# Half 1's self attention inside the cross attention stream, and chunk steps in two PSUM banks of their own

## The chip, the core and the metric

One Trainium2 chip, one of its cores. The kernel is one decoder layer in a single launch. The metric is device time in microseconds (us) of a whole execution, the median of several runs.

## The reference, cut to what matters

The layer takes x (1024 rows of 128) and a context of 6404 rows of 128, in fp32, with 16 heads of size 8:

```python
x = x + self_attn(layernorm(x))          # causal, 1024 queries x 1024 keys, low-rank projections
x = x + cross_attn(layernorm(x), ctx)    # 1024 queries x 6404 keys, softmax over all keys
x = x + ffn(layernorm(x))                # quantised feed-forward, 384 wide
# attention: softmax(q @ k.T / sqrt(8)) @ v, head by head, then an output projection
```

## The kernel before

**Units and groups.** The queries are in two halves of 512 rows (half 0, half 1). The 16 heads are 8 pairs, and a unit is one pair, one tile of 128 keys and one half of the queries: TensorE (PE) writes its scores into two PSUM banks (128 x 1024 values), ScalarE (ACT) takes their exponential into the tile `PR`, and every two units (a group) PE multiplies them with the values, eight small matmuls in `four_heads` (line 1393), into an accumulator bank. Self attention has 96 units (48 groups, in `SETS` = 6 sets of 16 units: sets 0 and 1 are half 0, sets 2 to 5 half 1). Cross attention has 408 groups of 51 key tiles, that is 816 units; this is the stream `XU`, whose scores rotate over the bank pairs 0-1, 2-3, 4-5, with accumulators in banks 6 and 7. In the stream most groups take their exponential on ACT (line 781); every ninth takes it on VectorE (DVE) as a polynomial in 7 passes over each unit (`powers`, lines 1077 to 1097), where `on_vector(g)` says so: `g % 9 == 2`, 41 groups, from g = 20 on.

**The prologue.** Self attention needs, ahead of a set's units, the row maxima of its scores. A loop over d = 0 to 95 on each engine (16 values of d to a set) computes them: PE makes two score blocks per d (`block_scores`, line 1352), DVE reduces each (lines 981 and 983). After a set, DVE forms the negated maxima, PE turns them (`neg_rows`), DVE copies them out (line 964) and the SP queue writes them as rows into `QQ` (`shift_rows`, line 217). The same loop carries two more things. For d below 51 it does one step of the context's chunk pipeline (`CHUNK_STEPS`: for chunk c at d = 4c the key matmul, at 4c+1 the value matmuls, at 4c+2 the turn of the next chunk, at 4c+3 the norms), with copies on ACT, splits on GpSimd (POOL) and stores of the keys to memory. From d = 22 (`LEAD`) it does self unit d - 22 and its products. And at the values of d in `HALF_STEPS` it finishes half 0 (turn the output back, project, residual, normalise, make the cross queries, bound their scores, spread them by 12 DMAs over `QQ`). After the loop 22 self units are left, then the stream begins, once the cross queries of half 0 are spread and a flag from their bound is read (`check_bound`).

**Banks and order.** Every engine executes its queue in program order. In the prologue the score blocks, the turned maxima, all chunk steps and all half steps share one ring of three banks, 0 to 2 (`RING`, `ring`, `ring_bank`): the event at place n waits until the event at place n - 3 is read out (`freed_by`). Self units use the bank pairs 3-4 and 5-6 in turn, their products bank 7. In the stream, `products_behind` writes the order of the products by hand, and the units at the places in `LATE_STEPS` carry half 1's finishing steps (from place 2 on) and the turning of the feed-forward weights.

Of the kernel before, what the change touches and what calls it, by code (L numbers as in the profile page):

```python
# [23 lines left out]
P = 128  # L24
# [20 lines left out]
SETS, PER_SET, LEAD = 6, 16, 22  # L45
# [3 lines left out]
HALF_STEPS = dict(back0=60, back1=61, attn_t=64, project=66, norm_t=71, query=73, norms=78)  # L49

LATE_STEPS = dict(back0=2, back1=5, attn_t=8, project=11, norm_t=17, query=20, norms=24, weights0=27, weights1=30, weights2=33)
# [20 lines left out]
GROUPS = 2 * 2 * 2 * KT  # L72


LAG = 2
# [3 lines left out]
def build(nc, x, ctx, wdq, wuq, wdkv, wuk, wuv, wo_s, wq, wk, wv, wo_x, wg, wu, wd,  # L79
# [6 lines left out]
    with st:  # L86
# [139 lines left out]

        def cross_group(g):

            n, at = divmod(g, 2 * KT)
            return n // 2, n % 2, at // 2, at % 2  # L230

        def on_vector(g):

            return g % 9 == 2 and 18 <= g and g + 16 < GROUPS and not 195 <= g < 204

# [20 lines left out]
        def products_behind():  # L256
# [3 lines left out]
            for n, (g, k) in enumerate(XU):  # L260
                scored += not on_vector(g)
                behind.append([])
                if n % 18 in PERIOD[1] and scored >= 2 * act + 5 or scored >= 2 * act + 8:
                    behind[n].append(act_groups[act])
                    act += 1
                if n % 18 == PERIOD[2] and vec < len(VECTOR) and PLACE[(VECTOR[vec], 0)] < n - n % 18:
                    behind[n].append(VECTOR[vec])
                    vec += 1
# [3 lines left out]
        def last_place(j):  # L272

            return max(PLACE[(g, k)] for g in range(2 * TILES * j, 2 * TILES * j + 2 * TILES) for k in range(2))
# [4 lines left out]
        CLOSES = [max(n for n, gs in enumerate(BEHIND) for g in gs if g // (2 * KT) == p) for p in range(4)]  # L279
# [46 lines left out]

        def ring_events():

            events = []
            for d in range(SETS * PER_SET):  # L330
# [8 lines left out]
        RING = ring_events()  # L339
        RING_PLACE = {event: n for n, event in enumerate(RING)}  # L340

        def reduced(*event):

            return sum(e[0] in ("block", "neg") for e in RING[:RING_PLACE[event] + 1])

        def freed_by(event):

            kind, c = event[0], event[1]
            if kind in ("block", "neg"):
                return s["m_reduced"], reduced(*event)  # L350
# [8 lines left out]
            if kind == "norm":  # L359
                return s["n_reduced"], c + 1  # L360
            if kind in ("back0", "back1"):
                return fin[0]["attn"], int(kind == "back1") + 1
            if kind == "attn_t":
                return fin[0]["attnTc"], 1
            if kind == "project":
                return fin[0]["res"], 1
            if kind == "norm_t":
                return ln[1]["copied"], 1
            if kind == "query":
                return s["xq_rem"], 1  # L370
            return s["bound_col"], 1

        def ring_bank(*event):

            return RING_PLACE[event] % 3

        def half_bank(k, h, name):
# [3 lines left out]
            return 7 if h else ring_bank(name, 0)  # L381

        def chunk_bank(kind, c):

            if c == 0 and kind in ("turn", "key", "value"):
                return 7 if kind == "key" else 6
            return ring_bank(kind, c)
# [10 lines left out]
        def _(sp):  # L398
# [89 lines left out]
            shift_rows(4)  # L488
            shift_rows(5)
# [29 lines left out]
            for j in range(3, 4 * KT // TILES):  # L519
                sp.wait_ge(s["xs_ready"], last_place(j - 3) + 1)  # L520
                load_keys(j, kx_loaded[j % 3])
                if j == 4:
                    cross_queries(1)
# [1186 lines left out]
```

## Time and profile before

| What | us |
|---|---|
| median of 3 runs (1093.25 to 1098.4) | 1094.44 |
| the profiled execution | 1087.1 |
| its span, first to last instruction | 1085.1 |
| ACT busy in the span | 826.8 |
| PE busy in the span | 933.1 |
| DVE busy in the span | 785.4 |
| mean granted clock of PE, as a share of 2.4 GHz | 0.894 |

The span has three parts: the prologue to 293.8 us, the stream to 1002.8 us, and a tail of 82.3 us. The page's line of tenths shows the first part as the one where no engine is full: ACT is at 2 to 4 tenths up to slice 10, DVE at 3 to 6, PE at 7 to 9 with a clock that wavers between its two levels. From there to slice 37 PE and ACT stand at 9 tenths, DVE too from slice 16 on.

### The profile page before, as it was taken

The numbers are of one execution on the slowest core, as the hardware profiler recorded it, in microseconds if no ns is written. First come the engines' busy times: TensorE is split into PE (matmuls) and PEld (weight loads), VectorE is DVE, ScalarE is ACT, GpSimd is POOL, SyncE is SP. The second block draws the span as 40 slices with busy tenths as digits, with TensorE's granted clock in tenths as the row PEclk, the third lists the DMA queues.
The fourth block names the chain that finished last, engine by engine and source line by source line (L and its number), as shares of the span: only waits on it lengthen the run. The fifth ranks groups of instructions, "written<-read, shape, count | busy, mean of one in ns | idle before, by whom it ended". The sixth has DMA issues, their size and how long they took to land.

```text
span 1085.1 us, 16156 instructions
## 1 busy us (share of the span) xinstructions
PE 933.1 (86%) x6285; PEld 232.3 (21%) x6285; DVE 785.4 (72%) x1167; ACT 826.8 (76%) x945; POOL 84.9 (8%) x102
## 2 busy tenths in 40 slices
PE   7767788889798999999999988999999999999623
PEld 3323332212221111111111111111111111111302
DVE  6343346557224899999999964899999999992587
ACT  4424344245697999999999998999999999999140
POOL 5444332010010000000000000000000000000100
PEclk9756775658999999999999999999999999999766
DMA  3621212010013111111101111011111111110000
GB/s 88 177 77 51 75 31 55 2 36 9 2 38 52 33 28 29 30 28 29 33 25 34 30 29 29 24 34 28 29 30 34 28 29 34 28 25 1 0 0 20
DMA packets 54170, 37.77 MB, mean 35 GB/s; under 512 B 10428, under 2 KB 52864, under 8 KB 54080
## 3 DMA queue, kind: packets, MB, share of 16 engines
q1 hardware_dynamic: 51384, 31.60, 11.7%
q0 software_dynamic: 1632, 4.92, 1.7%
q8 instruction: 53, 0.87, 0.3%
q10 hardware_dynamic: 1072, 0.15, 0.1%
q14 instruction: 29, 0.24, 0.1%
HBM read 28.71 MB, written 7.87 MB: 34 GB/s over the span
## 4 chain that ended last, share of the span: by engine, by line
DVE 43%; PE 40%; issue 8%; ACT 7%; POOL 1%; DMA 0%; SPq 0%; POOLq 0%; DVEq 0%; ACTq 0%
PE ps L1393 17%; DVE YB L1088 8%; DVE KS L1091 8%; DVE KS L1094 8%; PE ps L1604 8%; DVE YB L1097 5%; ACT PR L781 5%; DVE KS L1077 4%; PE ps L1352 3%; DVE mx L983 2%; PE ps L1382 2%; PE ps L1278 2%; PE ps L1269 2%; DVE ps L981 1%; PE ps L1385 1%
## 5 line engine op out<-in xcount | busy, mean ns | idle before, releaser
L781 ACT ACTIVATE PR<-ps 128x1024 f32<-128x1024 f32 x734 | 682.9, 1086 | 28.4 <-PE ps L1604 27.1
L1393 PE MATMUL ps<-PR,VC 128*18 128x512 f32 x2936 | 389.0, 602 | 0.5 <-ACT PR L781 0.5
L1604 PE MATMUL ps<-QQ,KX 50*128 50x512 bf16 x1632 | 284.5, 387 | 38.4 <-DVE KS L1077 10.7
L1604 PEld LDWEIGHTS ps<-QQ,KX 50*128 50x128 bf16 x1632 | 71.8, 93 | 449.6 <-ACT PR L781 365.6
L1077 DVE TENSOR_SCALAR KS<-ps 128x1024 int32<-128x1024 f32 x82 | 100.0, 1220 | 33.1 <-PE ps L1604 33.0
L741 ACT ACTIVATE PR<-ps 128x1024 f32<-128x1024 f32 (+3 forms) x96 | 76.5, 811 | 52.6 <-PE ps L1385 32.8
L1088 DVE SCALAR_TENSOR_TENSOR YB<-KS 128x1024 f32<-128x1024 f32 x82 | 96.8, 1221 | 24.7 <-PE ps L1393 24.7
L981 DVE CUSTOM_DVE_ANT_0 ps<-ps,cmask 128x512 f32<-128x512 f32 (+3 forms) x128 | 60.5, 513 | 73.3 <-PE ps L1352 73.2
L1091 DVE SCALAR_TENSOR_TENSOR KS<-YB 128x1024 f32<-128x1024 f32 x82 | 96.5, 1217 | 0.0
L1094 DVE SCALAR_TENSOR_TENSOR KS<-KS,YB 128x1024 f32<-128x1024 f32 x82 | 96.4, 1217 | 0.0
L1097 DVE SCALAR_TENSOR_TENSOR YB<-KS 128x1024 f32<-128x1024 f32 x82 | 96.4, 1216 | 0.0
L983 DVE TENSOR_REDUCE mx<-ps 128x1 f32<-128x512 f32 x64 | 41.2, 685 | 47.8 <-PE ps L1352 47.8
L1393 PEld LDWEIGHTS ps<-PR,VC 128*18 128x18 f32 x2936 | 49.4, 96 | 109.5 <-issue 102.0
L584 POOL TENSOR_SCALAR veps<-moments 128x4 f32<-128x4 f32 x4 | 1.0, 252 | 790.7 <-DVE moments L823 790.7
L1352 PE MATMUL ps<-KS,QQ 48*128 48x512 bf16 (+1 forms) x192 | 48.9, 433 | 8.6 <-DVE mx L983 3.4
L1393 PE MATMUL ps<-PR,VS 128*18 128x512 f32 (+3 forms) x384 | 52.6, 633 | 0.9 <-DVE OT L970 0.9
L1083 DVE TENSOR_SCALAR KS<-KS 128x1024 int32<-128x1024 int32 x82 | 52.8, 685 | 0.0
L1080 DVE TENSOR_SCALAR KS<-KS 128x1024 int32<-128x1024 int32 x82 | 52.7, 684 | 0.0
L669 ACT ACTIVATE cpart<-ps 128x512 bf16<-128x512 f32 (+1 forms) x13 | 7.5, 580 | 51.9 <-PE ps L1269 31.0
L1382 PE MATMUL ps<-QQ,KS 50*128 50x512 bf16 (+3 forms) x192 | 43.3, 422 | 2.4 <-ACT PR L741 1.6
L1269 PE MATMUL ps<-CT,w_k 128*128 128x512 f32 (+1 forms) x26 | 21.4, 919 | 26.8 <-DVE kmax L891 26.8
L1393 PE MATMUL ps<-YB,VC 128*18 128x512 f32 x328 | 43.7, 605 | 0.0
(166 smaller groups left out, 544.4 us busy)
## 6 DMA issues: line engine op xcount, KB each, us to landing
KX<-ctx_k_parts SPq DMA_DIRECT2D x128, 72.0 KB
KX<-ctx_k_parts SPq DMA_DIRECT2D x128, 48.0 KB
ctx_k_parts<-cpart POOLq DMA_DIRECT2D x24, 192.0 KB, 3.1
C<-in_ctx SPq DMA_DIRECT2D x12, 256.0 KB, 4.4
KX<-ctx_k_parts SPq DMA_DIRECT2D x128, 24.0 KB
QQ<-q_parts SPq DMA_DIRECT2D x36, 64.0 KB
q_parts<-part SPq DMA_DIRECT2D x4, 384.0 KB, 2.8
self_k_parts<-kpart SPq DMA_DIRECT2D x4, 192.0 KB, 3.2
```

Of the source, the lines that this page charges most:

```text
L741: act.activation(PR[:, u % 8, :, lo:HALF], ps[:, b:b + 2, lo:HALF], ACT.Exp).then_inc(s["self_exp"], 1)
L781: act.activation(PR[:, (2 * ring + k) % 8, :, :], ps[:, b:b + 2, :], ACT.Exp, bias=BIAS0, scale=NATURAL).then_inc(s["x_exp"], 1)
L981: dve.tensor_tensor_reduce(ps[:, at, 0:n], ps[:, at, 0:n], cmask[:, HALF - n:HALF], 1.0, -3.0e38, ALU.add, ALU.max, dst).then_inc(s["m_red ...
L1077: dve.tensor_scalar(VB[k].bitcast(i32), ps[:, b:b + 2, :], BITS0, 0.0, ALU.add, ALU.max).then_inc(s["v_bits"], 1)
L1088: dve.scalar_tensor_tensor(YB[:, k], GB[k], C0, GB[k], ALU.add, ALU.mult).then_inc(s["v_step"], 1)
L1091: dve.scalar_tensor_tensor(GB[k], YB[:, k], C1, YB[:, k], ALU.add, ALU.mult).then_inc(s["v_step"], 1)
L1094: dve.scalar_tensor_tensor(GB[k], GB[k], C2, YB[:, k], ALU.add, ALU.mult).then_inc(s["v_step"], 1)
L1097: dve.scalar_tensor_tensor(YB[:, k], GB[k], C3, VB[k], ALU.add, ALU.mult).then_inc(s["v_exp"], 1)
L1352: mm(ps[:, at, 0:n], QQ[term_rows(slot), qt // 4, i, qt % 4 * P:qt % 4 * P + P], KS[term_rows(slot), i, HALF * high:HALF * high + n], star ...
L1382: last = mm(ps[:, b + a, lo:HALF], KS[head_rows(a), p, kt * P:kt * P + P], QQ[head_rows(a), qb, p, lo:HALF], start=True, stop=not diag)
L1393: last = mm(ps[32 * c:32 * c + 18, bank, lo:HALF], window, rows[c // 2][:, c % 2, lo:HALF], start=start and e == 0, stop=bool(stop and e = ...
L1604: last = mm(ps[:, b + a, :], KX[head_rows(a), j % 3, 2 * e + k, at:at + P], QQ[head_rows(a), qb, 4 * hb + 2 * e + k, :], start=True, stop= ...
```

## The change

- The prologue's loop is 80 long (`PRE` = 5 sets), and only the 32 units of half 0 follow in it (`PRE_UNITS`, `LEAD` = 24). They use one bank pair, 3-4, and unit u waits for the exponential of unit u - 1.
- Half 1's 32 self groups stand in the stream, after the first 102 cross groups (`SELF_FIRST` to `SELF_LAST`), as units like the others, on ACT alone, with four more accumulator changes (`accumulator`, `clear`, `close`). The stream has 440 groups.
- The maxima of set 5 and two turns of maxima are made in the stream: one event behind every fourth unit from place 3 to 135 (`LATER`, 34 events), all through bank 7.
- The maxima have the ring of three banks to themselves. Chunk steps alternate between banks 5 and 6, each waiting for the chunk step two before (`chunk_ring`); half 0's finishing steps have banks 3 and 4.
- `HALF_STEPS` lie closer (59 to 72, were 60 to 78). `LATE_STEPS` come after the self groups (place 268 + 10 on).
- No group goes to DVE before cross group 128. 29 are left of 41.
- On SP, the last two `shift_rows` and the cross queries of half 1 move to after loads 4, 15 and 22 of the stream's keys.

```diff
-SETS, PER_SET, LEAD = 6, 16, 22
+SETS, PER_SET, LEAD = 6, 16, 24
+PRE, PRE_UNITS = 5, 32
-HALF_STEPS = dict(back0=60, back1=61, attn_t=64, project=66, norm_t=71, query=73, norms=78)
+HALF_STEPS = dict(back0=59, back1=60, attn_t=62, project=64, norm_t=67, query=69, norms=72)
-LATE_STEPS = dict(back0=2, back1=5, attn_t=8, project=11, norm_t=17, query=20, norms=24, weights0=27, ...
+LATE_STEPS = dict(back0=10, back1=13, attn_t=16, project=19, norm_t=25, query=28, norms=32, weights0=35, ...
-GROUPS = 2 * 2 * 2 * KT
+SELF_FIRST, SELF_GROUPS = 2 * KT, 32
+SELF_LAST = SELF_FIRST + SELF_GROUPS
+HALF_1 = 2 * 2 * KT + SELF_GROUPS
+GROUPS = 2 * 2 * 2 * KT + SELF_GROUPS
...
         def on_vector(g):
-            return g % 9 == 2 and 18 <= g and g + 16 < GROUPS and not 195 <= g < 204
+            c = cross_index(g)
+            return g >= SELF_LAST and c % 9 == 2 and 126 <= c and g + 16 < GROUPS and not 195 <= c < 204
...
+                if n < 2 * SELF_LAST + 48:
+                    place = n % 2 == 0 and scored >= 2 * act + 5
+                else:
+                    place = at in PERIOD[1] and scored >= 2 * act + 5 or scored >= 2 * act + 8
...
         def ring_events():
             events = []
-            for d in range(SETS * PER_SET):
+            for d in range(PRE * PER_SET):
                 events += [("block", d, 0), ("block", d, 1)]
                 if d >= PER_SET and d % PER_SET == 2:
                     events.append(("neg", d // PER_SET - 1))
-                if step_behind(d):
-                    events.append(step_behind(d))
-                events += [(name, 0) for name, at in HALF_STEPS.items() if at == d]
-            return events + [("neg", SETS - 1)]
+            return events
+        def pass_events():
+            events = [("neg", PRE - 1)]
+            for x_ in range(PRE, SETS):
+                events += [("block", d, slot) for d in range(PER_SET * x_, PER_SET * x_ + PER_SET) for slot in range(2)]
+                events.append(("neg", x_))
+            return events
+        def later_behind(n):
+            return LATER[(n - 3) // 4] if n >= 3 and n % 4 == 3 and (n - 3) // 4 < len(LATER) else None
+        def chunk_bank(kind, c):
+            if c == 0 and kind in ("turn", "key", "value"):
+                return 5 if kind == "key" else 6
+            return 5 + CHUNK_PLACE[(kind, c)] % 2
...
+            def chunk_ring(*event):
+                at = CHUNK_PLACE[event]
+                if at < 2:
+                    pe.wait_ge(*((s["k_full"], 1), (s["v_copied"], 1))[at])
+                else:
+                    pe.wait_ge(*chunk_freed_by(*CHUNK_STEPS[at - 2]))
+                return chunk_bank(*event)
...
             def self_scores(u):
-                if u >= 2:
-                    pe.wait_ge(s["self_exp"], u - 1)
+                if u:
+                    pe.wait_ge(s["self_exp"], u)
...
             def cross_scores(n, g, k):
+                if (g, k) == (SELF_FIRST, 0):
+                    pe.wait_ge(s["neg_rows"], 16 * 2 * SPARTS * SETS)
...
+                if is_self(g):
+                    unit_scores(g - SELF_FIRST + PRE_UNITS // 2, k, b).then_inc(s["xs_ready"], 1)
+                    return
...
+                if later_behind(n):
+                    event = later_behind(n)
+                    if event[0] == "neg":
+                        neg_rows(event[1])
+                    else:
+                        block_scores(event[1], event[2])
```

## Rows read from the trace of the kernel before

**Rows 1.** Stages, in us: busy (x instructions) of each engine, PEclk, DMA share, GB/s.
```profile
35.45:67.82 32.37, 21.27 (x82) 9.39 (x82) 14.12 (x55) 10.84 (x19) 14.28 (x16) 0.71 0.57 139
67.82:91.83 24.01, 16.59 (x56) 7.66 (x57) 9.39 (x35) 7.68 (x12) 9.09 (x10) 0.50 0.23 69
91.83:167.67 75.84, 59.73 (x323) 24.78 (x324) 31.51 (x95) 32.85 (x54) 27.80 (x31) 0.75 0.19 52
167.67:191.71 24.04, 22.80 (x120) 5.79 (x120) 13.71 (x37) 10.36 (x17) 3.23 (x5) 0.50 0.21 51
191.71:243.30 51.59, 42.81 (x213) 11.52 (x211) 28.38 (x89) 20.21 (x24) 3.93 (x5) 0.60 0.08 18
243.30:293.81 50.51, 41.99 (x324) 10.83 (x322) 26.51 (x71) 29.96 (x38) 0.00 (x0) 0.89 0.05 7
293.81:341.04 47.23, 41.37 (x265) 10.26 (x265) 8.38 (x29) 39.23 (x44) 3.93 (x5) 0.89 0.23 45
341.04:523.07 182.03, 173.45 (x1296) 33.70 (x1298) 167.82 (x170) 178.64 (x194) 0.00 (x0) 1.00 0.11 30
523.07:1002.80 479.73, 454.32 (x3384) 87.37 (x3376) 405.53 (x409) 466.43 (x503) 0.00 (x0) 1.00 0.11 28
1002.80:1085.10 82.30, 34.56 (x147) 19.77 (x143) 58.28 (x111) 15.02 (x15) 5.21 (x9) 0.70 0.02 7
```

**Rows 2.** Page, costliest groups: busy, mean ns of one | idle before, its releaser.
```profile
L781 ACT ACTIVATE PR<-ps 128x1024 f32<-128x1024 f32 x734 | 682.9, 1086 | 28.4 <-PE ps L1604 27.1
...
L1077 DVE TENSOR_SCALAR KS<-ps 128x1024 int32<-128x1024 f32 x82 | 100.0, 1220 | 33.1 <-PE ps L1604 33.0
...
L1352 PE MATMUL ps<-KS,QQ 48*128 48x512 bf16 (+1 forms) x192 | 48.9, 433 | 8.6 <-DVE mx L983 3.4
```

**Rows 3.** Waits, 50 to 170 us: waiter <- engine waited for: us, times, longest.
```profile
PE ps L1269 <- DVE kmax L891: 22.5, 10, 2.7
```

**Rows 4.** Timeline, one chunk: start us, us, engine, line, out<-in, [idle before <-releaser].
```profile
56.32 1.81 PE L1269 MATMUL ps<-CT,w_k 128*128 128x512 f32 x2 [2.13 <-DVE kmax L891]
...
59.40 2.05 PE L1278 MATMUL ps<-w_v,CT 128*128 128x128 f32 x8 [0.83 <-ACT YB L670]
...
60.45 1.03 POOL L570 TENSOR_TENSOR YB<-cpart 128x512 bf16<-128x512 bf16 x1
...
64.11 0.58 PE L1286 MATMUL ps<-YB,headsum 128*128 128x512 bf16 x1 [0.56 <-ACT CT L658]
```

**Rows 5.** Timeline of the SP queue, the loads of chunks 4 to 6.
```profile
51.58 1.51 SPq L405 DMA_DIRECT2D C<-in_ctx  x3
```

**Rows 6.** All chunk loads (line 405), from issue to landing.
```profile
DMA to landing us min/median/max: 2.6/4.4/7.5
```

**Rows 7.** Timeline of the SP queue, the cross queries of half 0.
```profile
233.11 0.40 SPq L464 DMA_DIRECT2D q_parts<-part  x1
235.72 8.29 SPq L210 DMA_DIRECT2D QQ<-q_parts  x12
```

**Rows 8.** Timeline of PE, last groups of self attention and first of the stream.
```profile
282.13 0.39 PE L1382 MATMUL ps<-QQ,KS 50*128 50x512 bf16 x2
...
284.24 0.34 PE L1382 MATMUL ps<-QQ,KS 50*128 50x384 bf16 x2
...
286.24 0.28 PE L1382 MATMUL ps<-QQ,KS 50*128 50x256 bf16 x2
...
288.09 0.23 PE L1382 MATMUL ps<-QQ,KS 50*128 50x128 bf16 x2
...
293.81 0.82 PE L1604 MATMUL ps<-QQ,KX 50*128 50x512 bf16 x6 [3.48 <-issue]
```

**Rows 9.** Timeline of ACT, 12 self units of 1024 columns.
```profile
275.16 11.19 ACT L741 ACTIVATE PR<-ps 128x1024 f32<-128x1024 f32 x12 [1.49 <-PE ps L1382]
```

**Rows 10.** Timeline of ACT, 21 cross units without a stop.
```profile
632.07 19.36 ACT L781 ACTIVATE PR<-ps 128x1024 f32<-128x1024 f32 x21 [0.18 <-PE ps L1604]
```

**Rows 11.** Timeline of ACT, its longest idle time in the late steps.
```profile
330.82 1.02 ACT L781 ACTIVATE PR<-ps 128x1024 f32<-128x1024 f32 x1 [3.58 <-PE ps L1604]
```

More of the change, by code:

```diff
@@ L272, in last_place @@
         def last_place(j):
-            return max(PLACE[(g, k)] for g in range(2 * TILES * j, 2 * TILES * j + 2 * TILES) for k in range(2))
+            lo = 2 * TILES * j + (SELF_GROUPS if 2 * TILES * j >= SELF_FIRST else 0)
+            return max(PLACE[(g, k)] for g in range(lo, lo + 2 * TILES) for k in range(2))
         XU = cross_units()
@@ L278, in build @@
         BEHIND = products_behind()
-        CLOSES = [max(n for n, gs in enumerate(BEHIND) for g in gs if g // (2 * KT) == p) for p in range(4)]
+        CLOSES = [max(n for n, gs in enumerate(BEHIND) for g in gs if accumulator(g) == a) for a in range(6)]
         def set_pairs(x):
@@ L380, in half_bank @@
                 return 2 * h + (name in ("back1", "project"))
[L381 to L387, printed above, removed]
+            if h:
+                return 6
+            return 4 if name in ("back1", "project", "query") else 3
         def slow_done(qb):
@@ L754, in _ @@
             chunk_values(0)
-            for d in range(SETS * PER_SET):
+            for d in range(PRE * PER_SET):
                 if d % 4 == 1 and d // 4 + 1 < SPREAD_PAIRS:
@@ L1113, in _ @@
                 powers(j, g)
-            for n in range(left, 4):
-                pass_out(n)
+            for a in range(left, 6):
+                pass_out(a)
             for h in range(2):
@@ L1257, in chunk_turn @@
                 pe.wait_ge(ctx_loaded[b], 16 * (c // 4 + 1) if c < NCH else 16 * (c // 4) + 32)
-                bank = ring("turn", c) if c else 6
+                bank = chunk_ring("turn", c) if c else 6
                 for t in range(0, n, P):
@@ L1267, in chunk_key @@
                 pe.wait_ge(s["ctxT_ready"], c + 1)
-                bank = ring("key", c) if c else 7
+                bank = chunk_ring("key", c) if c else 5
                 mm(ps[:, bank, 0:n], w_k[:], CT[:, c % 2, 0:n], start=True, stop=True).then_inc(s["k_ready"], 1)
@@ L1274, in chunk_value @@
                 pe.wait_ge(s["ctxT_ready"], c + 1)
-                bank = ring("value", c) if c else 6
+                bank = chunk_ring("value", c) if c else 6
                 for t in range(0, n, P):
@@ L1419, in back @@
                     pe.wait_ge(s["self_out"], 2)
-                    ring(f"back{a}", 0)
+                    pe.wait_ge(s["self_exp"], PRE_UNITS)
                 elif k == 0:
@@ L1499, in _ @@
             pe.wait_ge(s["mask_loaded"], 32)
-            for d in range(SETS * PER_SET):
+            for d in range(PRE * PER_SET):
                 if d == 4 * SPREAD_PAIRS:
@@ L1619, in vector_products @@
                 pe.wait_ge(s["v_exp"], 2 * j + 2)
-                four_heads(VC[:, t], hb, e, [YB[:, k] for k in range(2)], 0, 6 + hb).then_inc(s["v_pv"], 1)
+                four_heads(VC[:, t], hb, e, [YB[:, k] for k in range(2)], 0, 6 + accumulator(g) % 2).then_inc(s["v_pv"], 1)
             cleared = closed = 0
@@ L1625, in _ @@
                 for done in BEHIND[n]:
-                    if done // (2 * KT) == cleared:
+                    if accumulator(done) == cleared:
                         clear(cleared)
```

288 lines of the change are left out of this document (141 added, 147 removed).

## The prediction

> **What bounds the kernel now.** I read the profile by stages first, since its averages mix three regimes [rows 1]. In the stream (341.04 to 523.07 us) ACT is busy 178.6 of 182.0 us, PE 173.5 and DVE 167.8: ACT ends last, the other two have 5 to 8% to spare. In the prologue (35.45 to 293.81 us) nobody is full: DVE is near 50%, ACT between 30 and 60%, PE at 66 to 95% with a granted clock of 0.50 to 0.89. So the prologue is made of waits and of a slow clock, and the stream of ACT's work. Next I asked what sets the pitch of each. The page's groups give the sizes: 734 exponentials on ACT, 82 units (41 groups) on DVE, 192 score blocks of the maxima at 48.9 us of PE together, 0.25 us each [rows 2]. The waits show what the key matmul of a chunk waits for: ten times 2.25 us for DVE's reading of the last chunk's norms [rows 3], and the timeline of one chunk shows two smaller waits, 0.83 and 0.56 us, of the same kind [rows 4].
>
> **The change, part by part: the stream.** Its last part, from group 128 of cross attention on, is the same in both kernels (same groups on DVE, same places), 479.7 us, and so is the tail, 82.3 us [rows 1]. What stands ahead of it changes. Before, 20 groups with half 1's late steps took 47.2 us and the next 108 took 182.0 us, 1.685 a group: together 229.3 us [rows 1]. Afterwards all 128 run on ACT alone. An unbroken run of ACT gives 19.36 / 21 = 0.922 us a unit [rows 10], 1.844 a group, 236.0 us for 128. The late steps cost 47.2 - 20 x 1.844 = 10.3 us beyond that pitch, 3.58 of it in one wait [rows 11]; their distances to each other are kept, so I keep the 10.3. To this come 32 self groups. A full unit takes 11.19 / 12 = 0.93 us of ACT [rows 9], and in a set of eight groups the last four lie on the diagonal: PE needs 2.11, 2.00 and 1.85 us for three of them by their starts at full clock, with the mask's matmuls [rows 8]. I take 4 x 1.865 + 2.11 + 2.00 + 1.85 = 13.4 for seven groups and nearly nothing for the eighth, since the products issued beside the diagonal in those rows belong to larger groups: 13.5 us a set, 54.0 for four. The stream's head is then 236.0 + 10.3 + 54.0 = 300.3 us, **71.0 more** than before.
>
> The 34 events of maxima among the units are hidden if PE has room: it is busy 173.45 / 108 = 1.61 us a group [rows 1], so two groups and one block take 3.21 + 0.25 = 3.5 us against ACT's 3.69. DVE has nothing else there. The cover is thin: the most they can cost is their whole time, 34 x 0.25 = 9 us, the least nothing; I take 1.5, near the low end because PE's sum is still below ACT's. The four new accumulator changes wait for things done tens of us before. SP's moved transfers keep their distance: keys are loaded two blocks ahead, 2 x 11 us, and the cross queries of half 1 hold the queue for 2.6 + 8.3 us [rows 7].
>
> **The prologue, chunk phase.** With the chunk steps in two banks, a key's bank is freed by the turn before it, so the 2.25 us per chunk go, and most of the 0.83 and 0.56. What is late next? First the chain inside a chunk: from the key matmul (56.32) over two ACT copies to the end of POOL's second step (60.45 + 1.03) are 5.2 us [rows 4]; with the norms (0.6) and the next blocks no chunk is shorter than 6.4 us. Then PE's own work: 21.27 us for three chunks, 16.59 for the next two, 59.73 for the next six, which carry 24 self units [rows 1]. PE's work is the longer one. In steps: key 1 starts 2 us earlier, at 33.5. Three chunks of 7.3 would bring key 4 to 55.4, but the data of chunk 4 is asked for by SP at 51.58, as now, since SP is busy spreading until then [rows 5], and lands 4.4 us later [rows 6]; after its turn, the norms and two blocks key 4 starts at 58.7 (now 67.82). Two chunks of PE work less two self units (16.6 - 1.2) bring key 6 to 74.1 (now 91.83). Six chunks of PE work, plus 2 us because one bank pair lets a unit wait for the last exponential (bounds 0, and 24 x 0.5 = 12 us), bring key 12 to 136 (now 167.67). The stretch to the first half step, 24.0 us now at half clock, has four units fewer and one d less: 20.6. So half 0's finishing begins at **156.6**, now 191.71.
>
> **The prologue, end.** Twenty d are left (60 to 79). Now they take 51.6 us: PE 42.8, DVE 28.4, with all of DVE's finishing work in it [rows 1]. The ten self groups that PE carries there (1.85 to 2.1 us at full clock [rows 8], about 3 at the clock of 0.60) go to the stream, so DVE's 28.4 is the floor; where PE does a finishing step with nothing else queued I add 7.6 us. The loop would end 36 us after 156.6. But the cross queries may end later: their store is issued 41.4 us after the first half step now (233.11 - 191.71); by the same steps at the new pace I estimate 27. The store takes 2.6 us and the 12 spreads 8.3 [rows 7]; for their landing the nearest row is the smallest of the loads, 2.6 [rows 6]. That is 40.5 us: the spread ends the prologue, and behind it stand the 3.5 us that PE spends before the first score in any case [rows 8]. First score at 156.6 + 44.0 = 200.6, now 293.8: **93.2 less**.
>
> **The sum.** 93.2 - 71.0 - 1.5 = 20.7 us less. Against the profiled execution that is a span of 1085.1 - 20.7 = 1064.4 and an execution of 1066.4 (2.0 lie outside the span). The median of the runs is 7.3 above the profiled execution; against it I forecast 1094.4 - 20.7 = **1074**. The two large terms almost cancel, so an error of a tenth in either is 7 to 9 us: the forecast's own range is 1060 to 1088.
>
> **Rival 1, slower: the chunk phase keeps its pace.** The ring's wait is removed, but PE then waits at the next thing: the load of chunk 4, the norms' input from POOL, ScalarE's single bank pair for self units. For it: POOL and ACT form a chain per chunk, and SP asks for data late [rows 4, 5]. Against it: the chain is 5.2 us in a period of 11 to 13. If the phase takes as long as now, half 0's finishing begins at about 186 instead of 156.6, the first score is at 230, 64 us less, and the kernel comes to 1094.4 + 72.5 - 64 = 1103. The point from which it decides is a first score at 221.
>
> **Rival 2: PE becomes the bound of the stream's head.** If the units that ACT alone serves run at PE's disturbed pace, 182.03 / 192 = 0.948 a unit (192 of the 216 units from 341.04 to 523.07 us are ACT's [rows 1]), the head's 256 cross units take 6.7 us more, and the maxima cost their full 9: 1074 + 6.7 + 7.5 = 1088.
>
> **Rival 3, slower: the clock.** Between 67.82 and 91.83 us PE was busy 16.6 of 24.0 us and was granted 1.2 GHz throughout (0.50); with self units from 91.83 on it had 0.75 [rows 1]. If the new phase, with less work per d at its end and a gap before the stream, is granted 1.2 GHz all through, the 59.7 us of six chunks become 59.7 x 0.75 / 0.50 = 90, 30 more: 1104. The Trainium skill (TensorE: Matmul & The Clock Gate, section "HAM oscillation — how this bites in real kernels") says that idle gaps between bursts of matmuls throw the clock back to its lower level. By that rule the trace agrees for the stretch at 0.50, which has a gap of 2 us in each chunk; but the change closes those gaps, so I give it little.
>
> **Rival 4, better: the gaps were what held the clock down.** If PE gets 2.4 GHz in chunks 4 and 5 too, their 15.4 us become 6.4 x 2 = 12.8, and six chunks at a clock of 0.9 take 52 instead of 62: 12 us more gained, 1062; with a loop end at the floor, 1057.
>
> **How the numbers follow.** Forecast (1060 to 1088) 0.52; rival 1 0.15; rival 2 0.12; rival 3 0.06; rival 4 0.15. The range has to leave out no more than 2 in 10: 1056 to 1098 takes in half of rivals 1 and 3 together at the upper end and most of rival 4 at the lower. A measurement of this kernel can tell 0.5%, 5.5 us, from no change. Faster by more: forecast 0.51, rival 4 0.15, a third of rival 2 0.04: 0.70. Within: 0.11, from rival 2 and the nearer half of rival 1. Slower: 0.19.
>
> **What would show it.** In the profile of the changed kernel: no wait of the key matmuls for the norms' reduction; keys 6 and 12 near 74 and 136; the first cross score near 201, behind the spread's landing; 0.92 us a unit in the stream's head with the maxima among them; the first DVE exponential 300 us after the first score; 480 us from there to the stream's end. It would be wrong if the chunk phase waits for loads or stores, if PE's clock falls, or if ACT is idle among the self groups.

## The result and the profile after

| What | us |
|---|---|
| before, median of 4 runs beside it (1083.38 to 1098.4) | 1093.85 |
| after, median of 4 runs (1049.79 to 1055.09) | 1052.22 |
| ratio, with its 95% interval | 0.9633 [0.956, 0.9707] |
| after, the profiled execution and its span | 1052.0, 1050.2 |
| forecast | 1074 (1056 to 1098) |

The kernel is 3.7% faster. The sign is as forecast; the gain is twice the 20.7 us of the sum, and the time lies 4 us below the range. Ratios here and below leave out a kernel's slow runs, those over 1.5% above its fastest, so they can differ from the quotient of the medians by up to 1%. The table of stages of the kernel after, same columns as [rows 1], cut at the first chunk's key matmul, keys 4, 6 and 12, the first half step, the first cross score, the ends of the cross groups, of the self groups and of the stretch without DVE, and the stream's end:

```profile
34.57:60.38 25.81, 17.81 (x83) 8.61 (x81) 13.31 (x51) 10.79 (x19) 14.15 (x15) 0.76 0.69 174
60.38:72.08 11.70, 9.78 (x50) 4.80 (x48) 9.43 (x39) 5.65 (x10) 9.42 (x11) 0.90 0.40 106
72.08:123.52 51.44, 45.45 (x325) 19.58 (x323) 30.52 (x92) 33.52 (x54) 28.60 (x31) 1.00 0.30 82
123.52:146.47 22.95, 18.82 (x108) 5.67 (x106) 16.35 (x42) 5.33 (x13) 4.69 (x8) 0.59 0.27 66
146.47:188.89 42.42, 24.25 (x70) 8.49 (x71) 29.41 (x100) 2.42 (x4) 3.93 (x5) 0.50 0.15 29
188.89:377.00 188.11, 179.09 (x1255) 34.42 (x1255) 27.28 (x62) 186.70 (x205) 0.00 (x0) 0.98 0.10 26
377.00:431.50 54.50, 53.02 (x452) 13.88 (x452) 1.38 (x2) 49.99 (x66) 0.00 (x0) 1.00 0.02 6
431.50:487.53 56.03, 50.20 (x350) 12.00 (x342) 9.08 (x30) 49.48 (x57) 3.94 (x5) 0.94 0.20 43
487.53:967.90 480.37, 453.83 (x3378) 87.41 (x3378) 405.71 (x408) 467.37 (x504) 0.00 (x0) 1.00 0.11 28
967.90:1050.20 82.30, 34.58 (x150) 19.77 (x143) 58.30 (x111) 15.02 (x15) 5.23 (x9) 0.70 0.02 7
```

Read it against [rows 1] in three steps. Key 12 starts at 123.52 instead of 167.67: 44.2 us less. From there to the first cross score it takes 65.4 us instead of 126.1: 60.8 less. The head of the stream, up to the part that both kernels share, takes 298.6 us instead of 229.3: 69.3 more. With 0.7 us in the rest the spans differ by 34.9 us, 1085.1 against 1050.2. The medians above differ by 41.6, seven more, because the four runs of the kernel before lay high: in later runs beside each other (experiment 8) the two kernels have medians of 1085.4 and 1050.5, again 34.9 apart. So the gain is 35 to 42 us.

What stands out is the third row. In six chunks PE is busy 45.45 us at a granted clock of 1.00, where it was busy 59.73 at 0.75 before [rows 1]. Multiplied out, 59.73 x 0.75 = 44.8: it is the same work. The clock made the difference in busy time, and my sum had carried the 59.7 over.

What is late in the first chunks now, on PE's timeline of the kernel after:

```profile
58.03 1.12 PE L1320 MATMUL ps<-ident,C 128*128 128x128 f32 x4 [6.57 <-DMA C<-in_ctx]
...
60.38 2.07 PE L1328 MATMUL ps<-CT,w_k 128*128 128x512 f32 x2
...
188.89 1.46 PE L1645 MATMUL ps<-QQ,KX 50*128 50x512 bf16 x6 [9.11 <-issue]
```

The turn of chunk 4 waits 6.57 us for its load, as the prediction said; the load is issued at 52.18 instead of 51.58 us and takes 5.9 us, not 4.4, to arrive. And ahead of the first cross score PE stands idle for 9.1 us, where it was 3.48 [rows 8]. The head of the stream, on ACT's timeline:

```profile
194.99 182.61 ACT L813 ACTIVATE PR<-ps 128x1024 f32<-128x1024 f32 x199 [0.76 <-PE ps L1645]
...
390.66 11.49 ACT L811 ACTIVATE PR<-ps 128x256 f32<-128x256 f32 x14 [0.66 <-PE ps L1433]
402.62 0.87 ACT L811 ACTIVATE PR<-ps 128x512 f32<-128x512 f32 x2 [0.47 <-PE ps L1433]
404.15 11.49 ACT L811 ACTIVATE PR<-ps 128x256 f32<-128x256 f32 x14 [0.66 <-PE ps L1433]
```

199 cross units run without a stop at 182.61 / 199 = 0.918 us, with all 34 events of the maxima behind their units: they cost nothing. A set of self units takes 404.15 - 390.66 = 13.49 us (forecast 13.5).

### The profile page after: what moved, and what is told of

Its sections match the earlier page's. It is cut to its first block, busy times and chain, and to the rows that moved or that the text cites. A ratio compares the mean times of both kernels' runs of the same rounds, so it can differ in the third digit from the quotient of the medians.

```text
span 1050.2 us, 15988 instructions
## 1 busy us (share of the span) xinstructions
PE 912.7 (87%) x6289; PEld 227.6 (22%) x6289; DVE 620.6 (59%) x999; ACT 842.0 (80%) x969; POOL 85.1 (8%) x102
## 4 chain that ended last, share of the span: by engine, by line
DVE 31%; PE 27%; ACT 24%; issue 11%; SPq 3%; DMA 2%; POOL 1%; POOLq 0%; ACTq 0%; DVEq 0%
ACT PR L813 20%; PE ps L1453 12%; PE ps L1645 6%; DVE YB L1143 6%; DVE KS L1149 5%; DVE KS L1146 5%; DVE YB L1152 4%; DVE KS L1132 3%; SPq L215 2%; ACT PR L811 2%; PE ps L1430 1%; PE ps L1410 1%; DVE mx L1013 1%; PE ps L1433 1%; PE ps L1337 1%
## 5 line engine op out<-in xcount | busy, mean ns | idle before, releaser
L813 ACT ACTIVATE PR<-ps 128x1024 f32<-128x1024 f32 x758 | 702.7, 1240 | 38.5 <-PE ps L1645 37.5
L1453 PE MATMUL ps<-PR,VC 128*18 128x512 f32 x3032 | 402.3, 603 | 0.5 <-ACT PR L813 0.5
L1132 DVE TENSOR_SCALAR KS<-ps 128x1024 int32<-128x1024 f32 x58 | 70.9, 1222 | 31.0 <-PE ps L1645 30.8
L1143 DVE SCALAR_TENSOR_TENSOR YB<-KS 128x1024 f32<-128x1024 f32 x58 | 68.5, 1222 | 17.0 <-PE ps L1453 17.0
L1149 DVE SCALAR_TENSOR_TENSOR KS<-KS,YB 128x1024 f32<-128x1024 f32 x58 | 68.3, 1219 | 0.0
L1146 DVE SCALAR_TENSOR_TENSOR KS<-YB 128x1024 f32<-128x1024 f32 x58 | 68.3, 1219 | 0.0
L1152 DVE SCALAR_TENSOR_TENSOR YB<-KS 128x1024 f32<-128x1024 f32 x58 | 68.3, 1219 | 0.0
L811 ACT ACTIVATE PR<-ps 128x1024 f32<-128x1024 f32 (+3 forms) x64 | 50.4, 1007 | 4.5 <-PE ps L1433 4.5
L1290 PE MATMUL ps<-zeros 128*128 128x512 bf16 x38 | 13.1, 517 | 35.0 <-DVE col L1183 33.8
L1430 PE MATMUL ps<-QQ,KS 50*128 50x512 bf16 (+3 forms) x192 | 32.7, 339 | 5.5 <-ACT PR L770 3.6
L1138 DVE TENSOR_SCALAR KS<-KS 128x1024 int32<-128x1024 int32 x58 | 37.4, 687 | 0.0
L1135 DVE TENSOR_SCALAR KS<-KS 128x1024 int32<-128x1024 int32 x58 | 37.3, 685 | 0.0
```

The source lines that it names most:

```text
L811: act.activation(PR[:, at, :, lo:HALF], ps[:, b:b + 2, lo:HALF], ACT.Exp).then_inc(s["x_exp"], 1)
L813: act.activation(PR[:, at, :, :], ps[:, b:b + 2, :], ACT.Exp, bias=BIAS0, scale=NATURAL).then_inc(s["x_exp"], 1)
L1132: dve.tensor_scalar(VB[k].bitcast(i32), ps[:, b:b + 2, :], BITS0, 0.0, ALU.add, ALU.max).then_inc(s["v_bits"], 1)
L1143: dve.scalar_tensor_tensor(YB[:, k], GB[k], C0, GB[k], ALU.add, ALU.mult).then_inc(s["v_step"], 1)
L1146: dve.scalar_tensor_tensor(GB[k], YB[:, k], C1, YB[:, k], ALU.add, ALU.mult).then_inc(s["v_step"], 1)
L1149: dve.scalar_tensor_tensor(GB[k], GB[k], C2, YB[:, k], ALU.add, ALU.mult).then_inc(s["v_step"], 1)
```

## The experiments

Two theories for the chunk phase stood at the start. **A**: the wait for the norms was worth its own length and, through the clock, about as much again. **B**: the banks did it all by removing waits, and the clock is only a reading beside it: with the wait put back it stays at 1.00, and filling the wait changes nothing.

**1 and 2. The old wait put back, alone and with PE kept busy in it.** In the changed kernel, ahead of each key matmul of chunk c; the second kernel has the same wait with six zeros matmuls of 512 columns ahead of it:

```diff
                 bank = chunk_ring("key", c) if c else 5
+                if c:
+                    keep_warm(6, bank)          # second kernel only
+                    pe.wait_ge(s["n_reduced"], c)
```

> The changed kernel, with the one wait put back that the ring of three banks made before: each chunk's key matmuls wait until VectorE has read the norms of the chunk before. Theory A (idle time and clock): the wait of about 2.1 us returns at 12 keys, 25 us, less the 6.7 us of waits at the value matmuls that it takes over; and because of these gaps TensorE's granted clock between key 6 and key 12 falls from 1.00 to 0.8 or less, which costs another 10 to 15 us. Key 12 near 150 to 158 us (123.5 in the changed kernel), time 1052 + 30 to 35. Theory B (idle time alone; the clock has another cause, such as fewer stops for self attention): the clock stays at 1.00, key 12 near 142, time 1052 + 19.

> As e1_key_waits, but TensorE spends the wait on six matmuls of zeros (512 columns, bf16) into the key's own free bank, about 1.3 us at the upper clock, before the same wait. Theory A: the gap is filled, the clock stays at 1.00, and only the wait itself is paid: key 12 near 142, time 1052 + 17 to 22, some 12 us below e1_key_waits. Theory B: the zeros change nothing, the time is that of e1_key_waits within 3 us.

With the wait alone: 1075.98 us (1070.32 to 1078.54, 10 runs), ratio to before 0.9909 [0.9863, 0.9956]. With zeros in it: 1066.88 us (1062.09 to 1069.86, 4 runs), 0.9858 [0.975, 0.9966]. The stretch from key 4 to key 6 and the one from key 6 to key 12, with the wait alone:

```profile
64.18:81.88 17.70, 13.56 (x48) 7.00 (x49) 9.22 (x35) 5.64 (x10) 8.39 (x10) 0.67 0.38 102
81.88:152.91 71.03, 54.87 (x324) 23.76 (x324) 31.46 (x95) 33.74 (x54) 28.61 (x32) 0.83 0.21 55
```

and with the same wait, filled (the first row starts in the zeros ahead of key 4, whose own matmul is at 61.40):

```profile
59.00:76.67 17.67, 14.61 (x66) 6.42 (x64) 11.47 (x44) 5.64 (x10) 11.52 (x13) 0.90 0.39 104
76.67:138.47 61.80, 54.16 (x360) 22.63 (x360) 31.47 (x95) 33.73 (x54) 27.70 (x30) 1.00 0.24 62
```

The first waits for the norms' reduction as the kernel before did [rows 3] (its waits, 60 to 150 us):

```profile
PE ps L1330 <- DVE kmax L924: 17.7, 8, 2.7
```

and so does the second, behind its zeros (its timeline of PE):

```profile
85.19 1.47 PE L1290 MATMUL ps<-zeros 128*128 128x512 bf16 x6
87.29 1.12 PE L1331 MATMUL ps<-CT,w_k 128*128 128x512 f32 x2 [0.64 <-DVE kmax L924]
```

Yet there key 12 starts at 138.5 instead of 152.9, the granted clock being 1.00 instead of 0.83, although the kernel with zeros does more work. So of the 29.4 us between the changed kernel's key 12 (123.5) and that with the wait (152.9), 15.0 are left when the wait is filled, and 14.4 go with the clock that falls when it is not: 9.2 between keys 6 and 12, 5.2 ahead of key 6. Three profiled executions with the changed kernel's chunk steps and loads have key 12 at 123.5, 125.1 (experiment 8) and 126.8 (experiment 6), so 14.4 us stand well clear of their scatter. Theory A holds; B would have had a clock of 1.00 and key 12 near 142 in both. A's sizes were too large: it had 142 for the second kernel's key 12, and times of 1082 to 1087 and 1069 to 1074. The medians differ by 9.1 us in the same direction, and the second kernel was profiled in the fastest of its four runs, 4.8 us below its median; the ratio intervals overlap. The separation rests on the two traces and on the ranges of the runs, which do not touch. Of the 44.2 us at key 12 this one wait, with its clock, gives back 29.4; the other 14.8 no run takes apart.

The Trainium skill (TensorE: Matmul & The Clock Gate, section "HAM oscillation — how this bites in real kernels") says that idle gaps between bursts of matmuls bring the clock down to its lower level. In direction the traces agree: 2 us of idleness in each chunk, 0.83; the same place filled, 1.00. But the gaps of the section's own example are longer than these, and here gaps of 2.0 to 2.7 us were enough.

**3. The two banks alone, on the kernel before.** Chunk steps in banks 5 and 6 with the changed kernel's `chunk_ring`, self units in the pair 3-4 alone, self attention, maxima and stream as before:

```diff
-                bank = ring("key", c) if c else 7
+                bank = chunk_ring("key", c) if c else 5      # turn, value, norm, values likewise
...
-                b = 3 + 2 * (u % 2)
+                b = 3
```

> The kernel before with one part of the change: the chunk steps in banks 5 and 6 by themselves, self units in the single pair 3-4, the pair's query spreads in bank 7; all self units and all maxima stay in the prologue. Theory A: this part carries the chunk phase's gain, key 12 at 124 to 130 instead of 167.7, about 40 us; the single pair then takes back some 0.3 to 0.5 us for each of the 22 units that stand alone at the end and the 45 beside the late maxima, 10 to 20 us; time 1094 - 20 to 30 = 1064 to 1074. Rival (the chunk phase became short because half 1's self units left its neighbourhood): key 12 stays above 150, time above 1085.

1063.3 us (1058.23 to 1065.89, 4 runs), ratio 0.9814 [0.9703, 0.9924]. PE's stages up to key 12 and from there to the first cross score:

```profile
74.05:124.13 50.08, 45.29 (x326) 19.58 (x324) 30.41 (x92) 33.46 (x55) 28.36 (x31) 1.00 0.30 82
124.13:268.11 143.98, 110.73 (x652) 28.92 (x651) 72.76 (x205) 61.41 (x79) 8.65 (x13) 0.70 0.09 20
```

Key 12 is at 124.1, as in the changed kernel: the new banks bring the 44 us without any unit being moved. But the first cross score is at 268.1, so 17.9 us are lost again behind key 12: 144.0 us where the kernel before needs 126.1.

```profile
167.67:293.81 126.14, 107.61 (x650) 28.13 (x652) 68.60 (x197) 60.53 (x79) 7.16 (x10) 0.70 0.10 20
```

The granted clock is 0.70 in both, and PE's busy time differs by only 3.1 us; what grew is its idle time, from 18.5 to 33.3 us. There a unit waits for the exponential before it, since one pair of banks is left.

**4. No DVE groups in the head, on the kernel before.** `on_vector` gives groups only from 126 on; nothing else changes.

```diff
-            return g % 9 == 2 and 18 <= g and ...
+            return g % 9 == 2 and 126 <= g and ...
```

> The kernel before, with no group on VectorE ahead of group 126, that is 29 groups on VectorE instead of 41, as in the changed kernel. It prices the work that comes back to ScalarE by itself. Theory A: ScalarE sets the pitch, 1.844 us a group in place of 1.685 for 108 groups: + 17.2 us, time 1094 + 17 = 1111. Rival (TensorE sets the pitch of the stream already): + 0 to 5.

1103.85 us (1097.91 to 1114.26, 4 runs), ratio 1.0222 [1.0099, 1.0346]. In its trace the stream, from the first cross score (286.3) to the last (1010.5), is 18.7 us longer than before. That is the price of taking DVE out of the head, and 128 groups on ACT alone (236.0 us by the prediction's sum plus 10.3 for the late steps, against 229.3) said 17.0. The rival, at most 5 us, is out, though the times scatter too much to give the size: by the medians the difference is 12.8 us, by the ratio 24. In the source the reason why DVE stays out of the changed kernel's head is plain, though no run tested it: DVE's polynomial keeps its passes in the buffer `KS`, which holds the keys of self attention until that is over.

**5. The loads of chunks 4 and 5 ahead of the second spreading on SP**, in the changed kernel:

```diff
+            load_chunk(4)
+            load_chunk(5)
             spread_parts(1)
...
-            for c in range(4, 7):
-                load_chunk(c)
+            load_chunk(6)
```

> The changed kernel with the loads of chunks 4 and 5 put on SP ahead of the spreading of half 1's parts instead of behind it. Theory: after the change the next thing that is late in the chunk phase is the data of chunk 4; PE waits 6.57 us for it at turn 4. The wait should go, key 4 should start at about 54 to 55 us instead of 60.4, key 12 and the first cross score each 5 to 6 us earlier (about 118 and 183.5), and the time be about 1047 us against 1052. Rival: the half's parts, now spread later, become late in the norms or blocks, or the loads land no earlier because SP's earlier DMAs fill the engines: key 12 stays at 123 and the time at 1052. A second rival: the wait only moves to chunks 6 or 7, whose loads keep their place; then key 6 gains and key 12 does not.

1047.7 us (1044.78 to 1054.51, 6 runs), ratio 0.9678 [0.963, 0.9726]. On PE's timeline key 4 now starts 5.5 us earlier, key 6 3.4 and the first cross score 7.2:

```profile
54.93 1.45 PE L1329 MATMUL ps<-CT,w_k 128*128 128x512 f32 x2
...
68.73 1.12 PE L1329 MATMUL ps<-CT,w_k 128*128 128x512 f32 x2
...
119.48 0.71 PE L1329 MATMUL ps<-CT,w_k 128*128 128x260 f32 x2
...
181.68 1.46 PE L1646 MATMUL ps<-QQ,KX 50*128 50x512 bf16 x6 [9.39 <-issue]
```

The load was the bound there. Its 5.5 us are 4.0 at key 12, since keys 4 to 6 ran at a granted clock of 0.63, against 0.90 in the kernel after. Of the 7.2 us at the first score, 3.2 are not the loads': they lie behind key 12, where the kernel after took 65.4 us at a clock of 0.53, this one 62.2 at 0.62, and the changed kernel too, profiled again (experiment 8), 62.3:

```profile
125.13:187.41 62.28, 38.03 (x175) 13.64 (x174) 45.51 (x141) 7.75 (x17) 8.62 (x13) 0.62 0.20 44
```

Of the kernel's time some 3 to 5 us follow, within what the medians scatter.

**6. The twelve spreads of the cross queries issued by two queues**, in the changed kernel: the six of slot 0 by SP, the six of slot 1 by ScalarE's queue.

> The changed kernel with half of the twelve small DMAs that spread half 0's cross queries issued by ScalarE's queue instead of SP's. Theory: the prologue ends with the store and these twelve DMAs (8.3 us of issue on SP from 174.6 us, then their landing), behind which PE stands 9.1 us; six on each queue should be out by about 179, and the first cross score should start 3 to 4 us earlier, at 185 to 186, the time be about 1048 to 1049 us. Rival: the last of them is not what PE waits for (the self blocks of the last sets, or its own 3.5 us of register work, end as late): no change in the first score, 1052.

1054.06 us (1050.35 to 1057.08, 6 runs), ratio 0.973 [0.9688, 0.9772]: no gain. SP's issue takes 4.16 us in place of 8.29 and PE waits as long as before:

```profile
171.91 0.40 SPq L492 DMA_DIRECT2D q_parts<-part  x1
174.53 4.16 SPq L215 DMA_DIRECT2D QQ<-q_parts  x6
```

```profile
188.71 1.46 PE L1647 MATMUL ps<-QQ,KX 50*128 50x512 bf16 x6 [9.11 <-issue]
```

So it is not the issue. The view of the DMAs from 165 to 192 us, in GB/s by slices of 0.675 us, of the kernel after

```profile
GB/s 0 0 0 0 0 0 0 0 0 0 0 96 346 141 0 0 53 53 150 68 80 79 80 82 73 70 87 71 82 70 70 9 0 0 0 0 0 24 0 0
```

and of this one

```profile
GB/s 0 0 0 0 0 0 0 0 0 0 0 121 355 106 0 0 93 108 83 83 77 74 71 82 82 77 71 74 80 82 50 0 0 0 0 0 24 0 0 0
```

show the store and then the transfers of the spread, 0.79 MB at 70 to 80 GB/s, which run for some 10 us, until 185 to 186 us, with one queue or with two. That left two candidates: the transfers, or PE's own steps for the bound's flag.

**7. Half of the spread first.** In the kernel of experiment 5: pairs 0 to 3, which the first 102 cross groups read, in twelve DMAs of 32 KB (six on SP, six on ScalarE's queue); pairs 4 to 7 behind them on SP, waited for only before the self groups.

```diff
-                fill_queries(sp, 1, xq_spread[h], h)
+                if h == 0:
+                    fill_queries(sp, 1, xq_spread[0], 0, slice(0, 4), (0,))
+                    fill_queries(sp, 1, s["lines_spread"], 0, slice(4, 8))
...
+            fill_queries(act, 1, xq_spread[0], 0, slice(0, 4), (1,))
...
                 if (g, k) == (SELF_FIRST, 0):
+                    pe.wait_ge(s["lines_spread"], 32 + 192)
```

> The changed kernel with the early loads (1047.7 us), where half 0's cross queries are spread in two portions: pairs 0 to 3, which the first 102 cross groups read, in 12 DMAs of 32 KB, six on SP and six on ScalarE's queue; pairs 4 to 7 in 12 more behind them on SP, waited for only before the self attention in the stream. Theory, from the run with the issue split over two queues, which gained nothing: the first cross score waits for the transfers themselves, 0.79 MB that move at some 75 GB/s until about 7 us after SP's last issue began to matter; half the bytes ahead of it end some 5 us earlier, the first score comes 4 to 5 us earlier (from 181.7 to about 177) and the time to 1043. Rival: the first score stands behind something else than the spread (PE's own steps for the bound's flag, 9.1 us of them): no change in either.

1039.28 us (1036.31 to 1041.96, 6 runs), ratio 0.9553 [0.9498, 0.9609]. The SP queue and PE of this kernel:

```profile
169.04 0.39 SPq L494 DMA_DIRECT2D q_parts<-part  x1
171.67 6.59 SPq L215 DMA_DIRECT2D QQ<-q_parts  x18
```

```profile
176.46 0.29 PE L1417 MATMUL ps<-KS,QQ 48*128 48x128 bf16 x1 [0.51 <-DVE mx L1020]
178.84 1.46 PE L1655 MATMUL ps<-QQ,KX 50*128 50x512 bf16 x6 [2.10 <-issue]
```

The first score stands 9.8 us behind the store's issue, in experiment 5 it was 17.1 (164.59 to 181.68); what is left ahead of it are PE's last block and 2.1 us of its own. The transfers of the spread ended the prologue. But fewer bytes ahead of the score are not the only difference. In slices of 1.08 us from 150 us on,

```profile
GB/s 0 0 0 0 0 0 0 0 0 3 18 2 0 0 0 0 0 0 0 335 39 76 124 116 143 105 107 86 23 0 0 16 0 0 0 0 0 0 0 136
```

the 24 smaller transfers move the same 0.79 MB at 76 to 143 GB/s, within 9 us, where the twelve larger ones had 70 to 80. How much of the gain is the smaller share and how much the higher rate no run separates. All six runs lie below the fastest of the changed kernel's ten (1049.12). The start of the store is 4.5 us later than in experiment 5 here, which nothing in the edit explains; the granted clock behind key 12 is 0.53 against 0.62.

**8. Two pairs of banks behind the chunk phase, self attention unmoved.** The kernel of experiment 3, but self units from the 31st on use pairs 3-4 and 5-6 in turn, as the chunk steps are over by then:

```diff
+TWO_PAIRS = 30
-                b = 3
+                b = 3 + 2 * (u % 2) if u >= TWO_PAIRS else 3
...
                 if u:
-                    pe.wait_ge(s["self_exp"], u)
+                    pe.wait_ge(s["self_exp"], u - 1 if u > TWO_PAIRS else u)
```

> The kernel before, with half 1's self attention left in the prologue, the chunk steps in two banks of their own (as in the run with two banks alone: first cross score at 268.1 us, 1063.3 us), and the self units from the 31st on, once the chunk steps are over, in two pairs of banks again. Theory: of the 43.5 us that two banks gain at key 12, some 18 are lost behind it because the self units there have one pair of banks, so that each waits for the exponential before it; with two pairs they come back: first cross score at about 250 us, and about 1045 to 1048 us, below the changed kernel without moving any self attention. Rival: what is lost behind key 12 is due to the granted clock (0.70 there) and to the order of the loop, not to the banks: first score 264 to 268 and 1060 to 1063.

1042.72 us (1031.52 to 1049.58, 6 runs), ratio 0.9606 [0.9546, 0.9667]. The first cross score is at 247.45, key 12 at 123.28: 124.2 us between them, not 144.0. The lost 18 us are back (2 more go with a clock of 0.77 instead of 0.70). I then ran the changed kernel and this one side by side:

> The changed kernel itself, beside the next one on one chip. Its head of the stream takes 298.6 us against 229.3 before, and its first cross score comes at 188.9 us; the kernel with two banks and two pairs but self attention unmoved has its first score at 247.5 and a head of 229.3. So moving half 1's self attention and its maxima takes 58.6 us off the prologue and puts 69.3 on the stream. Theory: the move loses 10.7 us against leaving them where they were, once the chunk steps have their two banks; this kernel's median is 1050 to 1054 and that of the other 9 to 12 us lower. Rival: the difference seen between two calls was drift of the chips, and both agree within 3 us.

> The kernel before with the chunk steps in two banks and two pairs of banks for the self units from the 31st on (self attention unmoved), beside the changed kernel on one chip. Theory: 1040 to 1043, 9 to 12 us below the changed kernel. Rival: within 3 us of it.

The changed kernel gave 1050.49 us (1049.12 to 1056.26, 6 runs), ratio 0.9714 [0.9671, 0.9758]; the unmoved one 1047.7 (1032.44 to 1051.45, 7 runs), 0.9683 [0.9641, 0.9726]. The 9 to 12 us I expected are not there; 2.8 us lie within the scatter, and the rival holds. The unmoved kernel scatters over 19 us, and three profiled executions show why: two of it, and that of experiment 9 below, whose code behind key 12 is the same. From key 12 to the first score, in experiment 8, in its repetition (which was profiled in its fastest run), and in experiment 9:

```profile
123.28:247.45 124.17, 101.18 (x653) 26.49 (x652) 72.32 (x205) 60.11 (x79) 8.67 (x13) 0.77 0.10 23
```

```profile
125.61:238.21 112.60, 89.03 (x651) 25.61 (x651) 72.19 (x205) 59.74 (x79) 8.68 (x13) 0.89 0.11 25
```

```profile
117.51:248.67 131.16, 109.47 (x652) 28.12 (x651) 72.40 (x205) 60.60 (x79) 8.66 (x13) 0.69 0.10 22
```

DVE's and ACT's busy times agree within 1 us; PE's differ by 20, but times the clock they are 77.9, 79.2 and 75.5. The same work takes 113 to 131 us of time by the clock it happens to get.

**9. Experiment 8 with the early loads of experiment 5.**

> The previous kernel (two banks for the chunk steps, two pairs of banks later, self attention unmoved) with the loads of chunks 4 and 5 ahead of the spreading of half 1's parts. Theory: 5 to 6 us less than without them, at key 4, key 12 and the first score alike. Rival: no gain, as in the changed kernel if the loads are no bound there.

1040.77 us (1036.84 to 1045.89, 6 runs), ratio 0.9609 [0.9565, 0.9653]. Key 12 is 5.8 us earlier (117.51), the first score 1.2 us later (248.67): the third row above shows that the lower clock has taken the gain back in the profiled execution. The 5 to 6 us expected at the end are neither shown nor excluded.

**10 and 11. Zeros to raise the clock in the late prologue.** If the clock costs up to 18 us there, can it be bought? In experiment 9's kernel one zeros matmul ahead of each self unit from the 31st on and of one block of each pair from d = 44 on (I counted 102; they are 118, of which 113 stand behind key 12), and in experiment 5's kernel one ahead of each of the last 72 blocks. The edit of the second:

```diff
                 at = ring("block", d, slot)
+                if 44 <= d < PRE * PER_SET:
+                    keep_warm(1, at)
```

> The fastest kernel so far (two banks for the chunk steps, two pairs of banks behind them, early loads, self attention unmoved; 1040.8 us) with one zeros matmul of 512 columns on PE ahead of every self unit from the 31st on and of one block of each pair from the 45th on, 102 in all, each into the bank that the next matmul overwrites. From key 12 (117.5 us) to the first cross score (248.7) PE is busy 109.5 of 131.2 us at a granted clock of 0.69. Theory: it is the low clock that makes PE so busy there, and more matmuls raise it: at 1.00 the old work is 109.5 x 0.69 = 75.6 us and the zeros are 102 x 0.22 = 22, so the stretch shortens by some 15 to 25 us and the time comes to 1018 to 1027. Rival: the clock does not rise, or not enough, and the zeros only add their own time, 102 x 0.22 to 0.43 = 22 to 44 us less PE's free 22: the same or up to 20 us more, 1041 to 1060.

> The changed kernel with the early loads (1047.7 us) and one zeros matmul ahead of each block of the maxima from the 45th pair to the prologue's end, 72 in all. There (119.48 to 181.68 us) PE is busy 38.5 us at a granted clock of 0.62, DVE 45.5. Theory: the last part of the prologue is a chain of PE and DVE steps that alternate; zeros raise the clock and halve PE's share of each link: first cross score 5 to 10 us earlier, 1038 to 1043. Rival: what counts there is DVE's work and PE has room, so neither the clock nor the zeros matter: 1047; or the zeros stand in the way at half clock, 72 x 0.43 = 31 us, some 10 us later.

The first: 1042.52 us (1038.43 to 1049.16, 6 runs), ratio 0.9589 [0.9528, 0.965], no gain. The second: 1054.06 us (1051.73 to 1055.34, 6 runs), 0.9692 [0.9636, 0.9748], some 6 us slower than without. The stretch from key 12 to the first score of the first:

```profile
119.47:249.16 129.69, 116.53 (x765) 35.61 (x764) 72.35 (x205) 60.70 (x79) 8.47 (x12) 0.96 0.09 22
```

The clock rose to 0.96, as the theory said, and the 129.7 us are no less than the 131.2 without. A zeros matmul takes 0.32 us from start to start in its timeline, 113 of them 36 us; 116.5 x 0.96 = 112 less 36 leaves 76, the work of the rows above. The zeros ate what the clock gave. In the second the clock behind key 12 rose from 0.62 to 0.85 and the last block still ended 56.0 us behind key 12 (52.8 in experiment 5). DVE is busy 45.5 us in both, so more clock for PE does not shorten that stretch; that DVE and the chain of finishing steps set its pace is argued from this. Its first score comes 11.2 us later than in experiment 5: 5.3 of them stand at key 12 already, 3.2 follow up to the last block, and for the 2.6 behind it I have no cause.

## Why the prediction was wrong

| Step | forecast | measured |
|---|---|---|
| key 4 | 58.7 | 60.4 |
| key 6 | 74.1 | 72.1 |
| key 12 | 136 | 123.5 |
| first half step | 156.6 | 146.5 |
| first cross score | 200.6 | 188.9 |
| from it to the first DVE exponential | 301.8 | 298.6 |
| the stream from there | 479.7 | 480.4 |

**The step that failed** is a term of the sum: "six chunks of PE work", 59.73 and 2 more for the single bank pair, 62 us, and "two chunks of PE work less two self units", 15.4. They took 51.4 and 11.7: 14.2 us less, of which a late key 4 (+1.7) gives some back, so key 12 is 12.5 us early. What was mis-sized is PE's busy time, carried over from a lower clock, and with it the wait, priced at its own length alone. I read PE's busy times at granted clocks of 0.75 and 0.50 as the size of the work, and removed the waits that experiments 1 and 2 show to have held the clock there. Rival 4 named this mechanism, with 52 and 12.8 us and a time of 1057 to 1062, and had 15% of the chance. Its own row spoke for it: PE at 0.50 exactly in the stretch with a 2 us gap per chunk and no self units, which I had even quoted.

**What held.** That a key's bank is freed by the turn before it, that the load of chunk 4 is next (experiment 5), that the chain inside a chunk does not hold back the phase, although "no chunk is shorter than 6.4 us" was wrong: from key 5 (66.54) to key 6 (72.08) it is 5.54. The two stretches of half 0's finishing (22.95 and 42.42 us against 20.6 and 44.0), with DVE busy 29.41 us in the second (28.4). The head of the stream: 188.1 us for 102 groups, 54.5 for the self groups (54.0), 56.0 for the late part (58.2), and nothing for the maxima (1.5). Rivals 2 and 3 did not come about: 0.918 us a unit, and a clock of 1.00 in the chunk phase.

**Right with a wrong reason.** The cross queries' spread ended the prologue, 16.9 us from the store's issue to the first score, by 2.6 + 8.3 + 2.6 + 3.5 = 17.0. But the 8.3 us of issue are no cost of their own (experiment 6); the bytes are (experiment 7), and the 3.5 us "in any case" are 2.1 in experiment 7 and 1.85 in the repetition of experiment 8.

**The base.** I compared with the profiled execution and added 7.3 us to reach the median. That margin belonged to three runs of the kernel before (1093.25 to 1098.4) and not to the kernel: in 46 later runs it takes 1074.2 to 1100.8 us, with medians of 1085.4 to 1091.1 beside the experiments, and the profiled 1087.1 lies in their middle. The changed kernel, in ten runs, takes 1049.1 to 1056.3, and its profiled execution lies 0.2 us from its median, so the 7.3 us vanished. That it scatters less because less of PE's work is left at a varying clock is argued, not tested. Errors: 11.7 us at the first score, 3.2 in the head, less 0.7 in the rest: 14.2; with the 7.3 and rounding, the 22 between 1074 and 1052.

**What the change is worth, part by part.** The two banks: 44 us at key 12. Moving half 1's self attention: the prologue behind key 12 is 58.8 us shorter than in experiment 8 (65.4 against 124.2), the head 69.3 longer, of which 54.5 are the self groups and 14.8 about what experiment 4 gives for the DVE groups that can't run there. By these traces it loses 10.5 us; against the other two rows of experiment 8 (112.6 and 131.2 us) it loses 22 or 3.5, so the clock decides more than the move. By the medians side by side, 1050.5 and 1047.7, no difference can be told. What the move does show is a steadier time: 7 us from lowest to highest run, against 19. The two kernels that beat the changed one in every run are experiment 7 (1039.3) and, without any move, experiment 9 (1040.8), though neither was run beside the changed kernel.

## What to carry to other kernels

A busy time of PE is work divided by the clock. Multiply it by the granted clock of its stretch before it goes into a sum, then ask which clock the changed stretch will have; here, of the 29.4 us that one regular wait of 2 us cost, about half came through the clock. And before moving work out of a phase because the phase is slow, look whether the phase is slow for a reason that can be removed where it stands: two banks and a later second pair gave as much, by the medians, as the two banks and the move.

## What the runs showed that was not expected

- A wait of 2.0 to 2.7 us per chunk costs 29.4 us over a dozen chunks, of which 14.4 come through the clock: 0.83 with it idle, 1.00 with it filled, 71.0 against 61.8 us for six chunks.
- The same program, the same stretch, PE busy 89 us in one execution and 101 in another, by a granted clock of 0.89 or 0.77; with only the loads ahead of it changed, 109 at 0.69. The kernel's time ranged over 19 us.
- Raising the clock with zeros pays in a wait, where PE is idle anyway (experiment 2), and not among work (experiments 10 and 11).
- Twelve spreads of 64 KB move at 70 to 80 GB/s whether one queue issues them or two, some 10 us for 0.79 MB, while the store ahead of them reaches 346 GB/s in a slice. The same bytes in 24 transfers of 32 KB moved at 76 to 143 GB/s.
